# Attention and line sweeps: one sum of all key tiles of an image before the product with ones, instead of two

**Trace summary.** How to read it: one execution, slowest core, us unless ns; L and a number is a source line. 1 busy time by engine, 2 the same in 40 slices (tenths; PEclk the granted TensorE clock), 3 DMA queues, 4 the chain that set the end, 5 groups by cost and what they waited for, 6 DMA issues and landing times.

```text
span 407.6 us, 13025 instructions; the slowest of 8 cores (404.3 to 407.6 us)
## 1 busy us (share of the span) xinstructions
PE 387.3 (95%) x5480; PEld 308.3 (76%) x5480; DVE 309.3 (76%) x874; ACT 154.9 (38%) x325; POOL 187.6 (46%) x166
## 2 busy tenths in 40 slices
PE   7996988999999999999999998999999989999997
PEld 3565867777777677677677554989999989999996
DVE  3999975797888788798898977666666666667665
ACT  1782655565666566466465676400000000000000
POOL 8400355884888988869777020122211111114342
PEclk9999898999999999999999999999999999999999
DMA  7468584134133313214100003100000000000111
GB/s 176 147 159 217 169 233 162 41 93 129 42 93 99 71 66 87 60 66 106 39 2 2 3 2 96 82 4 2 4 4 3 2 4 3 3 2 3 53 54 69
DMA packets 14341, 27.04 MB, mean 66 GB/s; under 512 B 1690, under 2 KB 10090, under 8 KB 14154
## 3 DMA queue, kind: packets, MB, share of 16 engines
q1 hardware_dynamic: 14246, 26.19, 23.0%
q10 hardware_dynamic: 36, 0.02, 0.0%
HBM read 16.78 MB, written 9.31 MB: 64 GB/s over the span
## 4 chain that ended last, share of the span: by engine, by line
PE 74%; DVE 15%; issue 3%; ACT 3%; DMA 3%; SPq 1%; DVEq 0%; ACTq 0%
PE ps_t L1223 14%; PE ps_m L1223 11%; PE ps_t L1019 11%; PE ps_o L1223 10%; PE ps_o L1149 9%; PE ps_m L1005 9%; DVE row_max L804 6%; PE ps_o L1044 2%; PE ps_o L1165 2%; PE ps_k L1080 1%; DMA qstack<-max_rows 1%; DMA cst<-small_dram 1%; DVE stats L798 1%; DVE sums L518 1%; DVE recip L884 1%
## 5 line engine op out<-in xcount | busy, mean ns | idle before, releaser
L804 DVE TENSOR_REDUCE row_max<-ps_m 128x1 f32<-128x512 f32 x208 | 122.3, 635 | 33.3 <-PE ps_m L1005 33.1
L703 ACT ACTIVATE probs<-ps_t 128x512 f32<-128x512 f32 x177 | 96.5, 596 | 65.3 <-PE ps_t L1019 63.8
L518 POOL TENSOR_TENSOR sums<-probs 128x1024 f32<-128x1024 f32 x23 | 54.6, 2374 | 79.9 <-ACT probs L703 79.9
L518 POOL TENSOR_TENSOR sums<-sums,probs 128x1024 f32<-128x1024 f32 x36 | 85.5, 2376 | 7.0 <-ACT probs L703 2.4
L1005 PE MATMUL ps_m<-kstack,qstack 96*128 96x256 f32 x384 | 83.2, 298 | 1.4 <-DVE row_max L804 1.3
L1019 PE MATMUL ps_t<-qstack,kstack 98*128 98x256 f32 x354 | 80.1, 309 | 3.9 <-DMA qstack<-max_rows 2.3
L1019 PEld LDWEIGHTS ps_t<-qstack,kstack 98*128 98x128 f32 x354 | 55.1, 191 | 23.6 <-issue 12.8
L1005 PEld LDWEIGHTS ps_m<-kstack,qstack 96*128 96x128 f32 x384 | 61.6, 194 | 4.8 <-DVE row_max L804 2.8
L612 POOL COPY state<-before 128x104 f32<-128x104 f32 x44 | 12.1, 274 | 105.0 <-DVE before L969 105.0
L1149 PE MATMUL ps_o<-probs,v 128*32 128x256 f32 x768 | 51.9, 385 | 0.0
L1223 PE MATMUL ps_o<-before,w_pairs 128*64 128x91 f32 x960 | 47.7, 241 | 0.0
(11 more groups left out here) (144 smaller groups left out, 459.1 us busy)
## 6 DMA issues: line engine op xcount, KB each, us to landing
parts_of_k_and_q<-parts SPq DMA_DIRECT2D x29, 256.0 KB, 3.5
kstack<-parts_of_k_and_q SPq DMA_DIRECT2D x17, 256.0 KB, 3.6
qstack<-parts_of_k_and_q SPq DMA_DIRECT2D x12, 256.0 KB, 4.0
kstack<-parts_of_k_and_q SPq DMA_DIRECT2D x17, 128.0 KB, 3.5
x_all<-x_dram SPq DMA_DIRECT2D x4, 512.0 KB, 8.8
w_later<-sweep_dram SPq DMA_DIRECT2D x1, 1728.0 KB, 8.4
qstack<-parts_of_k_and_q SPq DMA_DIRECT2D x12, 128.0 KB, 3.9
out_dram<-out_cols SPq DMA_DIRECT2D x3, 416.0 KB, 2.4
```

Source lines behind the costliest of these rows:

```text
L518: engine.tensor_tensor(sums[:, place, :], first, probs[:, tile % P_RING, :], ALU.add).then_inc(s_add[adder], 1)
L703: nc.scalar.activation(probs[:, n % P_RING, 512 * half:512 * half + 512], score_bank(2 * n + half)[0][:, :], ACT.Exp, scale=SCALE).then_in ...
L804: vec.tensor_reduce(row_max[:, p % 2, w, half:half + 1], ps_m[m % M_RING][:, 0:n * L], AX.X, ALU.max).then_inc(s_mr, 1)
```

**Timings so far.**

| what | value |
|---|---|
| time, median of 3 runs | 410.18 us (409.35 to 410.29) |
| profiled execution, its own time | 409.44 us |
| its span on the slowest core (core 2) | 407.6 us |
| spans of all cores | 404.3 to 407.6 us |
| busy, whole span: PE, DVE, ACT, POOL | 387.3, 309.3, 154.9, 187.6 us |
| chain that ended last: PE, DVE | 74%, 15% |
| busy from 130 to 160 us: PE, DVE, ACT, POOL | 29.51, 23.42, 19.37, 27.34 us |
| busy from 190 to 220 us: PE, DVE, ACT, POOL | 29.60, 26.35, 16.03, 23.90 us |
| busy from 220 to 250 us: PE, DVE, ACT, POOL | 27.30, 26.31, 21.25, 4.48 us |

**Computes.**

```python
# layer 0, over 26 tokens (directions) per sample, 256 positions, 4 heads of 32 channels
q = xt @ wq.T + bq
k, v = (kv @ w.T + b)                     # kv: the 3 or 4 neighbour images of each image
scores = einsum('btqhd,btkhd->bthqk', qh, kh) / math.sqrt(dh)
attn = softmax(scores, axis=-1)           # over all positions of all neighbours
out = einsum('bthqk,btkhd->btqhd', attn, vh) @ w_out.T + b_out
x = x + out(groupnorm(x))
# layer 1: four line sweeps (down, up, right, left) over groupnorm(x), added to x
new = cur + relu(conv1d(prev, w))         # 9 taps, 15 steps each
```

**Modification.** Of each of the first eleven images all tiles are now one group. GpSimd adds tiles 0 to 5 (three neighbours) or 0 to 6 (four), VectorE adds tile 7 of the images 1, 3, 4, 5, 6 and 8, in slot 10 of the image; of image 10 GpSimd adds all eight. The one product with ones comes in slot 11, where it was slot 6 (tiles 0 to 3) and slot 8 or 10 (the rest). Inversion, division, projection, sum with the input and statistics all come one slot later, for the images up to 11. An add that continues a sum waits for the engine that did the add before it.

```diff
-INVERT_AT, DIVIDE_AT, PROJECT_AT, Y_AT, Y_STATISTICS_AT = (11, 12), 13, 14, 15, 16
+SUMS_AT, LAST_ADD_AT = 11, 10
+INVERT_AT, DIVIDE_AT, PROJECT_AT, Y_AT, Y_STATISTICS_AT = (12, 13), 14, 15, 16, 17
...
-Y_STAGE_SLOTS = (97, 99, 101)
+Y_STAGE_SLOTS = (98, 100, 102)
...
     if p < OWN - 2:
-        return [(tiles[0:4], POOL), (tiles[4:], POOL)]
+        return [(tiles, POOL)]
...
-            _slot, _place = _slot + 2, len(_used) % S_RING
+            _slot, _place = max(_slot + 2, 8 * _p + SUMS_AT if _p < OWN - 2 else 0), len(_used) % S_RING
             for _u in _tiles[1:]:
-                ADDITIONS[_adder][8 * _p + _u + 1] = (UNIT0[_p] + _u, _place, _u == _tiles[1],
-                                                      _used[-S_RING], _added[_adder])
+                _sum_by, _at = (_adder, _added[_adder]), 8 * _p + _u + 1
+                if _p < OWN - 3 and _u == 7:
+
+                    _adder, _at = VECTOR, 8 * _p + LAST_ADD_AT
+                ADDITIONS[_adder][_at] = (UNIT0[_p] + _u, _place, _u == _tiles[1], _used[-S_RING], _sum_by)
...
-                engine.wait_ge(s_add[adder], before)
+                engine.wait_ge(s_add[before[0]], before[1])
```

**Outcome.** The kernel now needs 1.8% more time.

The changed kernel is slower: 422.87 us median of four runs (416.51 to 438.33) against 410.24 us. The median is drawn up by two runs in which one die's cores had a far lower granted clock than the others'; such runs are left out of this and every other ratio here, and the two that remain (416.51 and 418.16 us) give a ratio to the kernel before of 1.0175, with an interval of 1.0129 to 1.0221, which is 7.2 us on 410.2. The forecast was 406.4 us.

The account below looks back on a forecast made before the run. TensorE was taken to bound the kernel between about 76 and 220 us. Products removed, 4.7 us, less 0.9 us for pauses and the later stretch, gave 3.8 us: 410.2 - 3.8 = 406.4 us, range 404.8 to 409.2 us.

Parts of the forecast that it names:

- 0.9 us for pauses that don't fit and for the stretch after 220 us: Allowance taken off the gain for unfitting pauses and, after 220 us, VectorE's pace and image 11's later division: 0.9 us.
- The way to the other side: VectorE's adds held by GpSimd's, delaying row maxima and TensorE: 12.5 us lost, 418.0 us; chance of slower by over 0.3%: 0.07.
- 11 x 0.43 = 4.7 us of products removed: TensorE's path: each of the first eleven images has one row sum product less, 0.43 us each, 4.7 us in all.
- fills that pause nearly exactly: After slot 10's row maxima: VectorE's new add of 1.16 us goes into its 1.44 us wait for TensorE.
- few waits there: TensorE asks for the sum one slot later, so few waits were expected there; no separate size given.
- They fit: GpSimd's six adds for a four-neighbour image, 14.8 us, fit the image's time even at a period of about 15.0 us.
- The sweeps, the steps behind the attention, only shift: The sweeps from 252 us on were to move in time only, with no gain or loss priced.

**Why the prediction was wrong.**

The forecast was 3.8 us faster; the measurement 1.75% (7.2 us) slower. The main cause: two VectorE instructions with both sources in SBUF now meet an add of GpSimd and are held until it ends (2.18 us for 1.22 us of work, 2.25 us for 0.17), and TensorE pauses behind them (1.6 and 3.6 us) and falls to its lower clock. From VectorE's first add of image 11 to the first sweep the kernel took 30.1 us before and 39.2 us after, the whole loss and more. With the three stages of y's tables (which normalise the attention's result) back in their old slots that stretch was 32.0 us, with image 10's sum in two groups again 35.4 us, and with both 29.7 us, and the kernel was then 0.7% faster than before (ratio 0.9927, 0.9899 to 0.9956), although it still had the merged sums of ten images and all six adds on VectorE.

- **Step that failed: "0.9 us for pauses that don't fit and for the stretch after 220 us".** The stretch alone lost 9.1 us. The 0.9 us was sized without looking at what would stand beside what there. (a) Image 10's sum, with seven adds in place of six, keeps GpSimd busy until 219.8 us; VectorE's first add of image 11 began at 218.7, took 2.18 us in place of 1.22, and the last row maxima behind it came late. TensorE's pause was 1.6 us, and matmuls ran at 1.2 GHz behind it. With three filler matmuls in that pause, VectorE's add held as before, 3.1 us of the stretch came back. (b) The stages of y's tables, one slot later, put a square of 128x11 elements behind the start of GpSimd's add of image 12: 2.25 us in place of 0.17, TensorE paused 3.6 us, and its clock fell again (0.77 from 235 to 250 us). The kernel before with nothing but the later slots had this collision too, with an end stretch of 35.6 us.
- **The way to the other side was named, with a wrong place and a chance of 0.07 for any slower time.** The prediction's rival was that VectorE's add is held until a running GpSimd add ends. That is what happens: each held add ended 1.08 or 1.09 us after GpSimd's. I priced it for the six new adds, three of which it made longer than 1.22 us (by 0.4, 0.5 and 1.5 us on the slowest core), and not for the end, where it cost the most. The Trainium skill, SBUF — State Buffer, section "Who interferes with whom", states that a VectorE instruction with two SBUF inputs contends with a GpSimd instruction that reads SBUF, and that issue order decides who blocks. By that rule the trace agrees: 2.25 us for 0.17 us of work, and 0.42 us unchanged for a division with one source in PSUM.
- **11 x 0.43 = 4.7 us of products removed.** Mis-sized. The 0.43 us hold for a product that stands next to the values products. Alone in slot 11 the merged product costs 0.76 us. An image of four neighbours had two products beside values, so it saves 0.86 - 0.76 = 0.10 us; one of three neighbours had its second product alone already and saves 0.43. For seven images of the one kind and four of the other that is 2.4 us, an estimate from these rows. The gain before 218 us came from a part of the change that the forecast gave no price: with the later slots alone, and no product less, the time from GpSimd's first add of image 1 to VectorE's first add of image 11 fell from 155.8 to 151.4 us, while the whole change had 153.9 us. So merging the sums and giving VectorE the six adds gained nothing there on top of the later slots, and cost 2.5 us.
- **The add of the eighth tile by VectorE "fills that pause nearly exactly", with "few waits there".** Wrong in time. TensorE waited once for each of the six adds, 3.7 us in all, as VectorE comes to the add only behind two row maxima of slot 10, and TensorE asks for the sum at the end of slot 11, which is a short slot without values. On seven of the eight cores the pause near 145 us was followed by a fall of the clock (0.94 from 130 to 160 us). With both collisions removed and the eighth tile multiplied on TensorE instead, there were no such waits, that time from image 1 to image 11 fell from 154.3 to 151.5 us, and the ratio to the kernel before from 0.9927 to 0.9861.
- **"They fit", said of GpSimd's six adds in an image's time.** Only just: they took 15.8 us for image 5 where six took 14.8 before, as one was held behind VectorE's add, and the next image's first add followed at once. TensorE never waited for GpSimd before 218 us, but VectorE's next add came upon that late one and was held 1.5 us.
- **The sweeps, the steps behind the attention, only shift.** Right: from the sweep's start to the end of the span the slowest cores took 407.6 - 252.7 = 154.9 us before and 414.7 - 260.0 = 154.7 us after.

**What to carry to other kernels.**

Where one engine's order is fixed by slots, look at the whole table of who runs beside whom, and above all at its seams: a shift by one slot that is free in the steady state may lay a tiny instruction behind a long one of GpSimd on the way to TensorE. Price a pause of TensorE with the slower matmuls behind it: of the 3.8 us that the first collision cost, 3.1 came back with the pause merely filled. And price a matmul by its neighbours: the same product was 0.43 us behind matmuls of its own shape and 0.76 us between full-width ones.

**What the runs showed of the hardware.**

- VectorE's tensor-tensor with both sources in SBUF doesn't run beside GpSimd's: 0.17 us of work took 2.25 us, ending with GpSimd's add. GpSimd is held likewise: on core 5 of the changed kernel its add at 129.42 us took 3.18 us in place of 2.4, beside VectorE's add that began at 129.14. A reciprocal (0.94 us) and a division (0.42 us) with a source in PSUM were not longer beside it.
- The granted clock fell behind pauses of TensorE of 1.4 to 3.6 us, not on every core alike: behind the 1.4 us near 145 us on seven of eight, and the stretch behind VectorE's first add of image 11 was 38.4 us on one core and 41.5 on another. With the 1.6 us pause filled by three matmuls, the clock from 218 to 235 us was 1.00 on all eight cores, where the changed kernel had 0.70 to 0.90.
- Behind matmuls that write strips of 32 columns a pair of full-width scores takes TensorE 0.43 us, behind another such pair 0.24 us: 0.19 us for the change.
